# A two-layer interaction network on eight cores: the far factors as seven following rows per partition, the second unit's factors through DRAM, and the top network's seeds held in PSUM

## The edit

Only the first unit is still laid out on TensorE; the second goes by way of the scratch in DRAM, and its stores and loads are asked for between w2's sixth and seventh group. The far factors are read so that a partition gets seven rows of the scratch that follow each other (one run of 7 rows of 128 or 256 numbers) instead of seven rows three apart; the weights are permuted to suit. The dense part of the top network's first layer is computed near the start, kept in SBUF and copied into the PSUM banks by ScalarE in the last tile, as is the second bias; the second layer has the hidden values stationary and its weights moving, and the last product is a VectorE multiply with a sum, followed by one transpose. The places of weaving shift with it.

```diff
@@ -47,7 +47,9 @@
     assert WIDE >= FIELDS + SHIFTS - 1
 
 
-    LAID_OUT = 2
+    LAID_OUT = 1
+    FIRST_BURST = 2
+    W2_AHEAD = 6
     FIRST_BATCH, _, FIRST_GATHERS = SHAPES[0]
     FIRST_ROWS = [min(P, FIELDS * FIRST_BATCH - P * j) for j in range(FIRST_GATHERS)]
     assert all(n == 1 for n in UNIT_TILES[:LAID_OUT])
@@ -82,34 +84,39 @@
                  for tile in range(TILES) for k in range(NV[tile])]
 
 
-    LAY_AT, LAY_NEAR_AT, FAR_AT = 2, 2, (3, 4)
-    T_AT = [3, 3, 1, 1]
-    NEAR_AT = [None, 2, 0, 0]
-    X0_AT = [4, 5, 4, 4]
-    PAIRS_AT = [[4] * KT, [3, 3, 3, 3, 5, 5, 5], [1, 2, 4, 5, 7, 8, 9], [1, 2, 4, 5, 7, 8, 9]]
-    L1_AT = [[5, 5, 5, 6, 6, 6, 6], [5, 5, 6, 6, 7, 7, 8]] + [[6, 7, 8, 10, 11, 12, 13]] * 2
-    RELU_AT = [7, 8, 14, 14]
+    T_AT = [4, 3, 1, 1]
+    NEAR_AT = [4, 2, 0, 0]
+    X0_AT = [6, 5, 4, 4]
+    PAIRS_AT = [[5, 5, 5, 5, 7, 7, 7], [1, 1, 1, 1, 3, 3, 5], [2, 3, 4, 5, 7, 8, 9], [1, 2, 4, 5, 7, 8, 9]]
+    L1_AT = [[6, 6, 7, 7, 8, 8, 8], [4, 4, 5, 5, 6, 7, 7], [7, 8, 9, 10, 11, 12, 13],
+             [6, 7, 8, 10, 11, 12, 13]]
+    RELU_AT = [8, 8, 14, 14]
     LO_AT = [8, 8, 15, 15]
     P1_AT = 1
 
 
     SPLIT_FROM = [1, 1, 2, 2, 2]
-    HI_AT = [None, (0, 4), (0, 6), (0, 8), (1, 3)]
-    LO_W2_AT = [None, (0, 5), (0, 9), (1, 6), (2, 1)]
+    HI_AT = [None, (0, 2), (0, 6), (1, 2), (1, 5)]
+    LO_W2_AT = [None, (0, 3), (1, 1), (1, 6), (2, 1)]
 
     HELD = [UNIT_START[u] < max(SPLIT_FROM) for u in range(UNITS)]
     HELD_TILES = sum(n for n, held in zip(UNIT_TILES, HELD) if held)
 
     LATE_GATHERS = [(2, 1, 1, 1, 0, 0)] * 2
 
-    FOLD_AT, X2_AT, P2_AT = 6, 7, 9
-    assert TB * D == P and all(at <= FOLD_AT for at in T_AT)
+    FOLD_AT = [None] + [8 if tile == 2 else 6 for tile in range(1, TILES)]
+    X2_AT = [None] + [at + 1 for at in FOLD_AT[1:]]
+    P2_AT = 9
+
+    SEED_AT = (3, 5)
+    assert (a_before[LAST] + 2) % A_RING == A_RING - 2 and (v_before[LAST] + 3) % V_RING == 0
+    assert TB * D == P and all(at <= min(FOLD_AT[1:]) for at in T_AT)
 
     WARM_COLS = 256
-    WARM_UPS = (15, 2, 2)
+    WARM_UPS = (15, 2)
 
     HID1, HID2 = w_top1.shape[1], w_top2.shape[1]
-    C1, C2 = HID1 // P, HID2 // P
+    C1 = HID1 // P
     DENSE = dense_t.shape[0]
 
     CHUNK = 2 * GM * S
...
@@ -166,10 +173,12 @@
         wt1 = sb("wt1", [P, 2, HID1])
         wt1_dense = sb("wt1_dense", [DENSE, HID1])
         wt2 = sb("wt2", [P, C1, HID2])
-        wt3 = sb("wt3", [P, C2])
-        bt2 = sb("bt2", [1, HID2])
+        wt3 = sb("wt3", [BATCH, HID2])
+        bt2 = sb("bt2", [BATCH, HID2])
+        h1_dense = sb("h1_dense", [P, C1 * BATCH])
         hid1 = sb("hid1", [P, C1, BATCH])
-        hid2 = sb("hid2", [P, C2, BATCH])
+        hid2 = sb("hid2", [BATCH, HID2])
+        y_col = sb("y_col", [BATCH, 1])
         y_sb = sb("y_sb", [1, BATCH])
 
         yv = [pb(f"yv{i}", [P, GM * S]) for i in range(V_RING)]
@@ -180,19 +189,20 @@
         x2_ps = x2_bank[:, 0:P]
         x0_ps = x2_bank[:, P:P + UN_MOST // P * FIELDS]
 
-
-        FAR_BANKS = [[(0, 1), (2, 3), (4, 5), (6,)], [(0, 1, 2, 3), (4, 5, 6)]]
+        FAR_BANKS = [[(0, 1), (2, 3), (4, 5), (6,)]]
         far_bank_of = [[b for b, ts in enumerate(banks) for _ in ts] for banks in FAR_BANKS]
-        far_ps = [[(ya + yv if u == 0 else [near_ps, x2_bank])[b][0:KR, i * P:(i + 1) * P]
+        far_ps = [[(ya + yv)[b][0:KR, i * P:(i + 1) * P]
                    for b, ts in enumerate(FAR_BANKS[u]) for i in range(len(ts))] for u in range(LAID_OUT)]
         assert all(len(x) == KT for x in far_bank_of)
-        far_banks_before = [0, len(FAR_BANKS[0])]
+
+
 
         HALF = C1 // 2
-        h1_v_ps, h1_a_ps = x1_ps[:, 0:HALF * BATCH], near_ps[:, 0:HALF * BATCH]
+        h1_v_ps, h1_a_ps = x1_ps[:, 0:HALF * BATCH], ya[A_RING - 2][:, 0:HALF * BATCH]
+        dense_ps = yv[V_RING - 1][:, 0:C1 * BATCH]
         h1_ps = [(h1_v_ps, h1_a_ps)[c // HALF][:, c % HALF * BATCH:(c % HALF + 1) * BATCH] for c in range(C1)]
         idle_ps = ya[A_RING - 1][:, 0:WARM_COLS]
-        h2_ps = yv[0][:, 0:C2 * BATCH]
+        h2_ps = yv[0][0:BATCH, 0:HID2]
         y_ps = x2_bank[0:1, 256:256 + BATCH]
 
         ids_in = sem("ids_in")
@@ -200,6 +210,11 @@
         w1_in = [sem(f"w1_in{i}") for i in range(len(W1_PARTS))]
         w2_in = [sem(f"w2_in{c}") for c in range(len(w2_chunks))]
         mlp_in = sem("mlp_in")
+        dense_in = sem("dense_in")
+        dense_full = sem("dense_full")
+        dense_held = sem("dense_held")
+        h1_seeded = sem("h1_seeded")
+        h2_seeded = sem("h2_seeded")
         warm_set = sem("warm_set")
         routes_in = sem("routes_in")
         spread_in = sem("spread_in")
...
@@ -297,26 +312,30 @@
                 un = UNIT_TILES[u] * P
                 sp.dma_start(near[u][:], bass.AP(scratch[u].tensor, 0, [[0, KS], [un, FIELDS], [1, un]])
                              ).then_inc(near_in[u], 16)
+
                 for k in range(KS):
-                    sp.dma_start(far[u][k * FIELDS:(k + 1) * FIELDS],
-                                 bass.AP(scratch[u].tensor, k * un, [[un, FIELDS], [KS * un, KT], [1, un]])
+                    sp.dma_start(far[u][k * FIELDS:(k + 1) * FIELDS].rearrange("p t n -> p (t n)"),
+                                 bass.AP(scratch[u].tensor, k * KT * un, [[un, FIELDS], [1, KT * un]])
                                  ).then_inc(far_in[u], 16)
 
             sp.dma_start(ids_in_sb[:], ids_base).then_inc(ids_in, 16)
             sp.dma_start(routes_sb[:], routes).then_inc(routes_in, 16)
             sp.dma_start(spread_sb[:], spread).then_inc(spread_in, 16)
+            sp.dma_start(dense[:], dense_t).then_inc(dense_in, 16)
+            sp.dma_start(wt1_dense[:], w_top1[2 * P:2 * P + DENSE, :]).then_inc(dense_in, 16)
             sp.wait_ge(first_rows[0][FIRST_GATHERS - 1], 16)
-            for g in range(NG):
+            for g in range(W2_AHEAD):
                 load_w2(sp, g)
             for u in range(LAID_OUT, UNITS):
                 spread_factors(u, store_rows(u))
+                if u == LAID_OUT:
+                    for g in range(W2_AHEAD, NG):
+                        load_w2(sp, g)
                 if u == UNITS - 1:
-                    sp.dma_start(dense[:], dense_t).then_inc(mlp_in, 16)
                     sp.dma_start(wt1[:], w_top1[0:2 * P, :].rearrange("(k p) n -> p k n", p=P)).then_inc(mlp_in, 16)
-                    sp.dma_start(wt1_dense[:], w_top1[2 * P:2 * P + DENSE, :]).then_inc(mlp_in, 16)
                     sp.dma_start(wt2[:], w_top2.rearrange("(k p) n -> p k n", p=P)).then_inc(mlp_in, 16)
-                    sp.dma_start(wt3[:], w_top3).then_inc(mlp_in, 16)
-                    sp.dma_start(bt2[:], b_top2.rearrange("(a n) -> a n", a=1)).then_inc(mlp_in, 16)
+                    sp.dma_start(wt3[:], w_top3.partition_broadcast(BATCH)).then_inc(mlp_in, 16)
+                    sp.dma_start(bt2[:], b_top2.partition_broadcast(BATCH)).then_inc(mlp_in, 16)
             sp.wait_ge(y_set, 1)
             sp.dma_start(y_out.rearrange("b a -> a b"), y_sb[:]).then_inc(y_stored, 16)
             sp.wait_ge(y_stored, 16)
@@ -353,12 +372,12 @@
             pool.wait_ge(ids_in, 16)
             nc.gpsimd.tensor_tensor(ids_sb[:], ids_in_sb[:, 0, :], ids_in_sb[:, 1, :], ALU.add).then_inc(ids_based, 1)
             pool.wait_ge(ids_based, 1)
-            for u in range(LAID_OUT + 1):
-                if u == LAID_OUT:
+            for u in range(FIRST_BURST + 1):
+                if u == FIRST_BURST:
                     pool.wait_ge(x1_done, 1)
                 for j in range(SHAPES[u][2]):
                     gather(u, j)
-            later = iter([(u, j) for u in range(3, UNITS) for j in range(SHAPES[u][2])])
+            later = iter([(u, j) for u in range(FIRST_BURST + 1, UNITS) for j in range(SHAPES[u][2])])
             for tile in range(TILES):
                 for j in range(ADDS[tile]):
                     add_products(tile, j)
@@ -392,8 +411,6 @@
                     pe.wait_ge(near_in[u], 16)
                 if u:
                     pe.wait_ge(x0_set, u)
-                if u == LAID_OUT:
-                    pe.wait_ge(pairs_done, u * KT)
                 if u and UNIT_START[u - 1] > 1:
                     pe.wait_ge(x2_set, UNIT_START[u - 1] - 1)
                 for q in range(UNIT_TILES[u]):
@@ -423,6 +440,8 @@
                 return cols, ya[at % A_RING][:, 0:n * S], at
 
             def wait_bank(tile, g, at):
+                if KINDS[tile][g] == "V" and at == V_RING - 1:
+                    pe.wait_ge(dense_held, 1)
                 if KINDS[tile][g] == "V" and at >= V_RING:
                     pe.wait_ge(macs, group_ops[at - V_RING])
                 if KINDS[tile][g] == "A" and at >= A_RING:
@@ -467,37 +486,38 @@
                 add_blocks(vacc[:, tile % 2], 2, final=True).then_inc(x2_full, 1)
 
             def mlp_dense():
-                pe.wait_ge(mlp_in, 16 * 6)
-                pe.wait_ge(p1_done, UNITS)
```

(90 more changed lines are left out.)

## The computation

```python
e = jnp.stack([tbl_0[ids[:, 0]], tbl_1[ids[:, 1]], ..., tbl_38[ids[:, 38]]], axis=1)   # B, 39, 16
def cin_layer(x0, xk, W, b):
    return relu(jnp.einsum('bhd,bmd,shm->bsd', xk, x0, W) + b[None, :, None])
x1 = cin_layer(x0, x0, W1, b1)          # 128 maps
x2 = cin_layer(x0, x1, W2, b2)          # 128 maps
z = concatenate([x1.sum(-1), x2.sum(-1)], axis=-1)
h = concatenate([z, dense_ctx], axis=1)
h = maximum(h @ W_top1 + b_top1, 0.0)   # 272 -> 512
h = maximum(h @ W_top2 + b_top2, 0.0)   # 512 -> 256
y = h @ W_top3                          # 256 -> 1
```

## The kernel as it stood

| | |
|---|---|
| time, median of 3 runs | 108.63 us (107.95 to 109.52) |
| the profiled execution's own time | 107.09 us |
| its span, slowest core | 105.3 us (cores 102.2 to 105.3) |
| TensorE matmul busy | 98.3 us, 93% |
| VectorE / ScalarE / GpSimd busy | 66.4 / 59.2 / 72.8 us |
| granted TensorE clock, that core | 1.0 throughout |
| DMA | 10460 packets, 8.21 MB; 4193 packets under 512 B, 8986 under 2 KB |
| chain of waits, share by engine | PE 61%, DMA 24%, POOL 6%, issue 3% |

### Profiler output for the unedited kernel

The page is one execution under the profiler, slowest core; times in us unless marked ns, Lnnn a source line. Parts: engine busy times, 40 slices in busy tenths (PEclk is TensorE's granted clock), DMA queues, the critical chain, the costliest instruction groups (busy, mean ns, idle before and its releaser), DMA issues.

```text
span 105.3 us, 1630 instructions; the slowest of 8 cores (102.2 to 105.3 us)
## 1 busy us (share of the span) xinstructions
PE 98.3 (93%) x459; PEld 75.5 (72%) x459; DVE 66.4 (63%) x213; ACT 59.2 (56%) x196; POOL 72.8 (69%) x71
## 2 busy tenths in 40 slices
PE   5999999999997719999999999999999999999991
PEld 4788796547664217667688887888888888888990
DVE  1004176474999239849898568988748897778111
ACT  3100114437697923279835697894588788886110
POOL 0277405778999998969989668785846889896000
PEclk9999999999999999999999999999999999999999
DMA  0883599911256512383111799400000000000000
GB/s 7 173 213 51 119 227 237 369 45 12 20 22 183 172 23 19 37 219 126 12 22 52 203 217 179 131 8 0 3 6 0 0 3 0 0 0 0 0 6 0
DMA packets 10460, 8.21 MB, mean 78 GB/s; under 512 B 4193, under 2 KB 8986, under 8 KB 10451
## 3 DMA queue, kind: packets, MB, share of 16 engines
q1 hardware_dynamic: 8909, 7.08, 27.9%
q0 software_dynamic: 672, 0.17, 3.3%
q10 hardware_dynamic: 870, 0.86, 3.2%
HBM read 7.91 MB, written 0.20 MB: 77 GB/s over the span
## 4 chain that ended last, share of the span: by engine, by line
PE 61%; DMA 24%; POOL 6%; issue 3%; SPq 2%; ACT 1%; DVE 1%; DVEq 0%
PE x_ps L411 9%; DMA far<-x_scratch 8%; PE ya L442 7%; PE ya L443 7%; PE ya L447 7%; PE yv L442 6%; PE yv L443 6%; PE yv L447 6%; POOL rows L330 6%; DMA rows<-table,ids_sb 6%; DMA w<-w_t 4%; PE x_bank L452 4%; DMA ids_in_sb<-ids_base 3%; DMA x_scratch<-rows 2%; PE yv L494 2%
## 5 line engine op out<-in xcount | busy, mean ns | idle before, releaser
L595 ACT ACTIVATE prod<-ya,x 128x128 f32<-128x128 f32 x160 | 45.9, 376 | 19.0 <-PE ya L447 9.6
L691 DVE SCALAR_TENSOR_TENSOR vacc<-yv,x,vacc 128x128 f32<-128x128 f32 x136 | 38.7, 344 | 9.4 <-PE yv L447 7.0
L351 POOL TENSOR_TENSOR pacc<-pacc,prod 128x512 f32<-128x512 f32 x23 | 29.6, 1288 | 6.5 <-ACT prod L595 4.7
L330 POOL DMA_INDIRECT rows<-table,ids_sb x21 | 24.2, 1153 | 9.5 <-ACT x_held L580 5.0
L411 PE MATMUL x_ps<-far,w1s 120*128 120x256 f32 (+1 forms) x70 | 15.8, 340 | 2.9 <-DVE far L660 2.9
L411 PEld LDWEIGHTS x_ps<-far,w1s 120*128 120x128 f32 x70 | 11.4, 190 | 7.6 <-DVE far L660 4.0
L442 PE MATMUL ya<-w_hi,x_hi 128*128 128x512 f32 x32 | 14.3, 447 | 0.0
L442 PE MATMUL yv<-w_hi,x_hi 128*128 128x512 f32 (+1 forms) x32 | 13.9, 433 | 0.0
L443 PE MATMUL ya<-w_lo,x_hi 128*128 128x512 f32 x32 | 12.6, 392 | 0.0
L447 PE MATMUL ya<-w_hi,x_lo 128*128 128x512 f32 x32 | 12.5, 391 | 0.0
L443 PE MATMUL yv<-w_lo,x_hi 128*128 128x512 f32 (+1 forms) x32 | 12.2, 382 | 0.0
(11 more groups left out here) (76 smaller groups left out, 101.0 us busy)
## 6 DMA issues: line engine op xcount, KB each, us to landing
far<-x_scratch SPq DMA_DIRECT2D x9, 280.0 KB
w<-w_t SPq DMA_DIRECT2D x9, 256.0 KB, 6.1
wt<-w_top SPq DMA_DIRECT2D x2, 512.0 KB
w<-w_both ACTq DMA_DIRECT2D x1, 480.0 KB, 6.2
w<-w_both ACTq DMA_DIRECT2D x1, 360.0 KB, 8.5
near<-x_scratch SPq DMA_DIRECT2D x3, 120.0 KB
rows<-table,ids_sb POOLq DMA_INDIRECT x21, 3.7
w<-w_t SPq DMA_DIRECT2D x1, 192.0 KB, 7.1
```

Of the source, the lines that this page charges most:

```text
L330: nc.gpsimd.indirect_dma_start(out=rows[u][0:n, j * D:(j + 1) * D], out_offset=None, in_=table, in_offset=bass.IndirectOffsetOnAxis(ap=ids ...
L351: nc.gpsimd.tensor_tensor(out, out, pr[:, j + 1, :], ALU.add).then_inc(added, 1)
L595: last = nc.scalar.activation(prod[:, tile % PROD_BUFS, k, j * S:(j + 1) * S], bank[:, j * S:(j + 1) * S], ACT.Copy, scale=x0_scalar(tile, ...
L691: nc.vector.scalar_tensor_tensor(out=half, in0=bank[:, j * S:(j + 1) * S], scalar=x0_scalar(tile, GM * g + j), in1=half, op0=ALU.mult, op1 ...
```

## Forecast, written ahead of the run

The prediction took TensorE to bound the kernel almost from first to last. From 108.6 us it took 2.0 us for the third unit's earlier layer 1 and 1.8 us for the end, giving 104.8 us, range 102.4 to 107.4.

## On the chip

Run time went up by 6.5%.

The change made the kernel slower: 114.77 us, median of 4 runs (114.51 to 116.01), against 108.29 us for the kernel before measured beside it. The ratio is 1.065, 95% interval 1.048 to 1.082. The forecast was 104.8 us.

A forecast was written before the change was run, and what follows sets the result against it.

The forecast's parts named there:

- the travel of the third unit's far factors: Before the third unit's layer 1: seven following factor rows as one cut roughly 5 us of DMA travel to about 3.
- 0.5 us taken back: Third unit's stores, queued behind the second unit's far and four w2 groups: 0.5 us lost from the shorter travel.
- the 2.0 us entered: Third unit's layer 1 starts near 37, more likely 36.5 us, one 0.86 us group fewer before it: 1.5 to 2.0 gained.
- The third unit's gathers: Loads ahead of the third unit's stores: claimed unchanged, with 0.5 us counted only for the stores' later place in the queue.
- TensorE was only to arrive earlier at waits: Second unit's lay-out matmuls, about 2.9 us, leave TensorE, which only reaches waits for factors and w2 earlier; nothing more counted.
- The end: After the last tile's layer 2: dense and bias matmuls leave, 16 passes become 8 wider; 1.8 us gained.
- The way to the other side: Tile 0: w2's last four groups and the third unit's far land 4 us late, giving 109.5 us; slower 0.09.

## Looking back

### Why the prediction was wrong

**The main cause.** The second unit's way through DRAM. With a clean start, meaning the dense loads asked for behind w2's second group and the dense matmuls done inside tile 0, the kernel took 106.16 us with the second unit laid out on TensorE and 111.56 us with it through DRAM: 5.4 us. By the ratios to the kernel before that is 5.2%, and with the start as the change has it the same step is 5.1% (1.014 and 1.065), so the two causes add up. Some of it is the place of w2's last groups: asking for all of w2 ahead of the second unit gave 1.4 us back in the changed kernel. The lay-out on TensorE was about 3 us of small matmuls that needed no transfer. In its place some 480 KB more have to travel before the second unit's layer 1, between w2's groups, and TensorE stops in tile 0 for w2's last groups (2.4 to 4.0 us on the eight cores of that kernel) and on six of them for the second unit's near too (1.0 to 4.2 us).

In the profiled executions of this pair, in the mean of the cores, TensorE was idle for 7.4 us through DRAM and for 1.9 us without it, from 7 us on to the end of its last layer-2 group. Through DRAM every core also ran 6.8 us at 1.2 GHz there, 1.8 us of it idle, which is an estimated 2.5 us lost. Idle time and clock make 8.0 us more; less the 2.9 us of matmuls taken off, an estimated 5.1 us, against 5.2 us measured for the end of that last group (100.0 and 94.8 us).

**The second cause.** What the seeds (the dense part of the top network's first layer, computed near the start) put there: two loads and eight small matmuls, 3.2 us by the medians, 3.8% by the ratios to the kernel before: the changed kernel at 114.77 us against 111.56 us with the clean start. Two things act. The two dense loads ahead of the first rows delay them: the first unit's near came at 10.2 to 10.4 us in the mean of the cores in the four kernels without these loads (the kernel before, that with seven following rows alone, and the two with the clean start), and at 10.9 to 11.5 us in five that had them and no other edit ahead of near. And eight small dense matmuls stand where two wide idle ones stood, between near and far. Before 20 us, in the profiled executions, the clock fell to 1.2 GHz on five of eight cores of the changed kernel, on all eight when only the second unit was put back on TensorE, on one of eight when the matmuls were moved too, and on none when the loads were moved as well.

**Step by step.**

- **One long row in place of seven short ones was to cut the travel of the third unit's far factors from about 5 to about 3 us.** This is the step of the sum that failed first. With this part of the change alone the packets fell from 10460 to 8300, but from issue to first product it took 8.4 us in the mean against 8.5 us. The rate of w2's transfers, 298 GB/s, wasn't one that the far factors would reach once their rows are longer. The rows before were 1024 bytes already, and longer ones brought nothing. The Trainium skill, page "DMA: Bandwidth & Descriptors", section "Specifications", gives 512 bytes as the least transfer for full rate; the trace agrees. The sum also took more from this step than its own terms give: 2.0 us of travel less and 0.5 us taken back put the start of that unit's layer 1 at 37.7 us, not at 37 or 36.5, and even those, with 0.86 us of work fewer before it, are a gain of 1.3 to 1.8 us and not the 2.0 us entered.
- **The third unit's gathers were taken as unchanged, with 0.5 us for its stores' place in the queue.** Mis-sized by a factor of five to ten. The last store of the third unit's rows was issued at 24.2 us in the mean of the cores before and at 29.4 us after, 5.3 us later; between the two kernels with a clean start it was 24.3 and 27.1 us. From the issue of the last gather to that store it took 2.45 us before and 5.8 us after. With the second unit on TensorE and a clean start it was 2.45 us again, through DRAM with the same start 5.4 us. The gathers' number is unchanged, but they land while w2's last groups and the second unit's factors fill the DMA engines. The rest of the 5.3 us is the later start of the gathers themselves, which wait for the first unit's x1. Not all of this reaches the time: through DRAM with the clean start TensorE came late itself and waited 0.2 to 1.2 us for the third unit's products on seven cores (2.9 us on one).
- **TensorE was only to arrive earlier at waits, and nothing was counted for them.** The waits were foreseen and priced at nothing; this is the step that turned a gain into a loss. With the clean start, through DRAM, the stops before the second unit's factors and w2's last groups add up to 3.9 to 6.6 us on seven of eight cores (2.5 us on one), against the 2.9 us of matmuls taken off. They cost a second time: on every core of that kernel the first two passes after the stop for w2 took 1.97 to 2.08 us in place of 1.02 us. On its slowest core the granted clock was 0.54 over 28 to 32 us and 0.61 over 32 to 36 us. Idle matmuls put into the stops of the changed kernel gave back 2.0 us of the 6.5, their own time included. The fall doesn't follow every stop: with all of w2 asked for first it came in or after a stop of 2.2 us on one core, and didn't come after 3.6 us on another. The Trainium skill, page "TensorE: Matmul & The Clock Gate", section "HAM oscillation — how this bites in real kernels", tells of just this, a matmul loop that waits for DMA and starts cold each time; the trace of the slowest core agrees, with two passes of 512 columns at 1.02 us before its stops and 2.08 us after them.
- **The end was to be 1.8 us shorter.** Right in kind, a little over half of it came. From the end of the last layer-2 group to the end of the span it took 9.55 us in the mean of the cores before and 8.47 us after, 1.1 us less. The eight wide passes took 1.93 us, as long as the sixteen narrow ones (1.95 us). The sum of the last tile waits for GpSimd's last addition (0.44 us on each of the two slowest cores, after the matmuls that still stand before it), so that part of the removed work was under a wait already. With the second unit on TensorE and a clean start the end took 8.27 us.
- **The way to the other side was w2's last groups 4 us late, and 109.5 us.** It named the mechanism of the main cause, and a slower time was given 9 in 100. It was too low by 5 us, since it left out the clock and the start, and set the gains against it that didn't come.

**What the sum would have been.** As ratios to the kernel before: the seeds and seven following rows with a clean start and the second unit on TensorE 0.975 (0.964 to 0.986), the second unit through DRAM on top 1.027, the start as the change has it 1.065. The first is most of the gain that the prediction was after (104.8 of 108.6 us is 0.965), but without one of its three parts. Seven following rows alone gave 0.992.

**What stays open.** Why seven following rows alone give 0.8% without a shorter travel. How the 5.4 us part into waits and clock rests on the estimate from the traces above; the run with idle matmuls doesn't part them cleanly. The places where the second unit's work is woven in changed together with its way and weren't tried alone. And the delay of the first rows by the loads at the start is shown as a mean over cores; by which queue or engine it comes wasn't tried.

### What to carry to other kernels

Work taken off a busy engine is worth nothing where that engine then waits, and less than nothing where the replacement loads the resource it waits for: add up what all transfers in flight must carry by the time of the next use, and ask which small, latency-bound ones (here the gathers) will land among them. Price a stop of TensorE at its length plus the slow stretch that may follow it. Where the slowest of eight cores sets the time, question even small loads ahead of the one that starts the chain, and check it core by core.

### What the runs showed of the hardware

- The clock can fall without a stop. In one kernel with eight matmuls of 17 rows and 64 columns between near and far it fell on a core that had no stop over 0.3 us ahead of near, and layer 1 of the first unit took 3.35 us in place of 1.83 us; with two matmuls of 256 columns there, and stops of up to 1.7 us ahead of near, seven of eight cores kept the full clock. It needn't fall: three cores of the changed kernel, with the same small matmuls and near at 10.0 to 10.4 us, kept it there too.
- A stop doesn't always bring the fall: with all of w2 asked for first, TensorE stopped for 3.6 us on one core and its next two passes took 1.13 us; on another it stopped for 4.1 us and they took 2.07 us.
- Row length isn't always the lever: 840 rows of 1024 bytes and 120 of 7168 bytes took the same time from scratch to SBUF, 8.5 and 8.4 us from the first issue to the first use of the data.
- Gathers of 64 bytes a row took 2.45 us from the last issue to the store that waits for them where the DMA engines were quiet (8 to 13 GB/s on the slowest core at 22 to 26 us), and 5.8 us, in the mean of the cores, beside w2's last groups and the second unit's factors (267 to 293 GB/s at 26 to 30 us on one of the two slowest cores).
- One core of eight can decide: with seven cores at 102.7 to 104.8 us, the eighth's 111.3 us, after one fall of its clock at the start, was the kernel's time.
